# Layer 2 of a two-layer graph attention kernel: GpSimd's values without their wait on VectorE's masks

## The chip, the core and the metric

The kernel runs on one core of a Trainium2 chip (trn2). A core has five engines with an instruction stream each: TensorE (PE in the profile, its weight loads PEld), VectorE (DVE), ScalarE (ACT), GpSimd (POOL) and SyncE (SP, which here issues DMAs). They meet through semaphores alone. The metric is the device time of one execution in microseconds (us), lower is better; a number shown for several executions is their median.

## What is computed

Eight graphs (batches) share one adjacency matrix of 1024 x 1024 nodes, with 128 features a node. Layer 1 is a graph attention with one head, layer 2 one with eight heads of 16 features; each is followed by a residual and a layer norm. The change is in layer 2:

```python
x_proj = jnp.einsum('bnd,hdf->bhnf', x, W)
e_src = jnp.einsum('bhnf,hf->bhn', x_proj, a_src)
e_dst = jnp.einsum('bhnf,hf->bhn', x_proj, a_dst)
e = jax.nn.leaky_relu(e_src[..., :, None] + e_dst[..., None, :], ALPHA)
e = e + (beta * jnp.log(prior + EPS))[:, None, :, :]
e = jnp.where(adj[None, None, :, :] > 0, e, neg_inf)
attn = jax.nn.softmax(e, axis=-1)
h = jnp.einsum('bhij,bhjf->bhif', attn, x_proj)
```

## The kernel before

A leaky relu has two straight pieces, so the exponential of a score is one product of a source term and a destination term on either side of the bend. Layer 2 therefore needs no 1024 x 1024 exponentials: it needs to know for each pair of nodes on which side it lies (a comparison), and two sets of values, one for each side. The kernel works through 64 heads, numbered n = 8b + h for batch b and head h. For each head:

- **Compare** (L583 on ScalarE, L954 on VectorE): the source scores `srow`, broadcast to all partitions, are compared with each partition's destination score in eight instructions of 128 x 1024. A table gives 5 to 7 of them to ScalarE and the remaining 1 to 3 to VectorE. The results go to one of four buffers `C`.
- **Mask** (`mask`, L964, VectorE): one instruction over 128 x 2048 int32 ANDs the shifted comparison with the adjacency `Gt` into one of two buffers `Hm`, and signals `hm_ok`. It waits until TensorE has finished head n-2 (`hd_ps`), which read the same buffer.
- **Values** (`values`, L461, L467, L468, GpSimd): three dependent `tensor_tensor` instructions over 128 x 272 float32. The first multiplies the projected features `xp` by the destination terms `BD`; the other two split off rounding remainders. They fill one of four buffers `V` and signal `V_ok`. The first waits until TensorE has finished head n-4 (`hd_ps`), the last reader of this buffer, and until VectorE has finished mask n-2 (`hm_ok`).
- **Head** (`head`, L1304 to L1308, TensorE): per output tile of 128 nodes, one matmul with `csum`, eight with the mask `Hm` and eight with the negated adjacency `GtN`, all against `V`. It waits for the mask and the values of its own head and for the reduction of head n-2 (`red_ok`), which empties its PSUM accumulator (there are two, in the tiles OUT and HH).
- **Reduce** (`parts`, L993, VectorE): sums three column groups of the accumulator from PSUM into `Sb`.

VectorE's order is written out by hand. In round h of a batch it runs compare h+1, mask h, and the reduction of head h-2; behind these, round 1 has `combine` (L1004 to L1007, four instructions on `Sb`), round 5 `finish1` (statistics of the layer norm, L819 to L823) and round 7 `normalise1` (L1026, eight instructions that read PSUM). Round 8 belongs to head 0 of the next batch. TensorE runs heads 1 to 7 and head 0 of the next batch in a loop body, with the transposes of the batch before behind head 1 and its output projection behind head 3. GpSimd runs `values` for h = 0 to 7 in order and, behind the values of head 7, `rsqrt` (L419, L420) on the statistics of `finish1`; whatever waits there holds the values of the next batch's head 0.

The last reader of `V`'s buffer is head n-4, and mask n-2 itself waits for that same head. So dropping the wait for the mask leaves the order of reads and writes guarded by `hd_ps` alone.

Of the kernel before, what the change touches and what calls it, by code (L numbers as in the profile page):

```python
# [67 lines left out]
def gnn_kernel(nc, x, adj, w0, a0, w1, a_src, a_dst, beta, w_out, out):  # L68
    ctx = ExitStack()
    with ctx:  # L70
# [3 lines left out]
        def sem(name):  # L74
            return ctx.enter_context(nc.semaphore(name))
# [122 lines left out]
        def third(t, w):  # L198
# [43 lines left out]
        V_ok, v_lnk, ccmp_a, ccmp_v, hm_ok, hd_ps, red_ok = [sem(n) for n in  # L242
            ("V_ok", "v_lnk", "ccmp_a", "ccmp_v", "hm_ok", "hd_ps", "red_ok")]
# [12 lines left out]
        def l0_steps(eng, body):  # L256

            body(0, 0, 0)  # L260
            body(1, 1, 0)
            with eng.Fori(0, (BS - 4) // 2) as t:
                body(t * 2 + 2, 0, t + 1)
                body(t * 2 + 3, 1, t + 1)
            body(BS - 2, 0, BS // 2 - 1)
            body(BS - 1, 1, BS // 2 - 1)

        def is_first(b):
            return isinstance(b, int) and b == 0
# [114 lines left out]
        @block.gpsimd  # L384
        def _(pool):
            pool.memset(ident[:], 0.0).then_inc(set_lnk, 1)
            pool.wait_ge(set_lnk, 1)
            pool.affine_select(out=ident[:], in_=ident[:], compare_op=ALU.not_equal, fill=1.0, base=0,
                               pattern=[[-1, P]], channel_multiplier=1).then_inc(set_lnk, 1)
            pool.wait_ge(set_lnk, 2)  # L390
            pool.tensor_copy(identb[:], ident[:])
            pool.memset(ones_sq[:], 1.0)
            pool.memset(lneps[:], LN_EPS)
            pool.memset(mhalf[:], -0.5)
            pool.memset(zeros[:], 0.0)
            pool.memset(tiny[:], 0.0).then_inc(const_ok, 1)
            for q in range(2):
                pool.memset(crow0[q][:], 0.0).then_inc(set_lnk, 1)
            pool.memset(part_rows[:], 0.0).then_inc(set_lnk, 1)
            pool.wait_ge(set_lnk, 5)  # L400
            for k in range(3):
                pool.memset(part_rows[32 * k:32 * k + 1, :], EDGE).then_inc(set_lnk, 1)
                pool.wait_ge(set_lnk, 6 + k)
            for q in range(2):
                pool.memset(crow0[q][0:1, D:D + 1], float(N))
                pool.memset(hA[q][:, :, D:D + 1], 1.0)
            pool.memset(xp[:, :, :, DH:KW], 1.0)
            pool.memset(e_pad[:], 0.0)
            pool.memset(m8T[:], 0.0)
            pool.memset(idle_v[:], 0.0).then_inc(pad_ok, 1)  # L410

            pm = Links(pool, pm_lnk, 2)
            pt = Links(pool, pt_lnk, 1)

            def rsqrt(b):

                pt.begin(b)
                pool.wait_ge(mv1_ok, b + 1)
                pt.link(pool.tensor_tensor(rstd_e[:], mv[:, :, 1], lneps[:], ALU.add))  # L419
                pool.tensor_tensor(rstd[:], rstd_e[:], mhalf[:], ALU.pow).then_inc(rs1_ok, 1)  # L420
                pt.end()

            def rsqrt_shift(b):

                pm.begin(b)
                pool.wait_ge(mv_ok, b + 1)
                if not is_first(b):
                    pool.wait_ge(x1_ok, b)
                pool.tensor_tensor(nmean[:], zeros[:], mv[:, :, 0], ALU.subtract)  # L429
                pm.link(pool.tensor_tensor(rstd_e[:], mv[:, :, 1], lneps[:], ALU.add))  # L430
                pm.link(pool.tensor_tensor(rstd[:], rstd_e[:], mhalf[:], ALU.pow))
                pool.tensor_tensor(nshift[:], nmean[:], rstd[:], ALU.mult).then_inc(rs_ok, 1)
                pm.end()

            pool.memset(csum3[:], 0.0).then_inc(set_lnk, 1)
            pool.wait_ge(set_lnk, 9)
            pool.memset(csum3[0:1, :, VW - 1, 0], float(N)).then_inc(pad_ok, 1)

            def step(b, q, _):
                if not is_first(b):  # L440
                    rsqrt_shift(b - 1)
            l0_steps(pool, step)

            vl = Links(pool, v_lnk, 2)

            def values(b, h):


                n = b * H + h
                vl.begin(n)
                if h == 0:
                    pool.wait_ge(xp_ok, b + 1)
                    pool.wait_ge(bexp_ok, b + 1)
                if not (isinstance(b, int) and n < 4):
                    pool.wait_ge(hd_ps, n - 3)
                if not (isinstance(b, int) and n < 2):
                    pool.wait_ge(hm_ok, n - 1)
                v = V[h % 4]  # L460
                vl.link(pool.tensor_tensor(v[:, :, :, 0].rearrange("p t (k f) -> p t k f", k=2),  # L461
                                           xp[:, :, bass.ds(n, 1), :].to_broadcast([P, NT, 2, KW]),
                                           BD[:, :, bass.ds(n, 1), :].rearrange("p t o k -> p t (o k)").unsqueeze(3)
                                           .to_broadcast([P, NT, 2, KW]), ALU.mult))
                hi = v[:].bitcast(BF16).rearrange("p t f (k u) -> p (t f) k u", u=2)[:, :, :, 1]
                w = v[:].rearrange("p t f k -> p (t f) k")
                vl.link(pool.tensor_tensor(w[:, :, 1], w[:, :, 0], hi[:, :, 0], ALU.subtract))  # L467
                pool.tensor_tensor(w[:, :, 2], w[:, :, 1], hi[:, :, 1], ALU.subtract).then_inc(V_ok, 1)  # L468
                vl.end()

            def l1_batch(b):
                for h in range(H):
                    values(b, h)
                    if is_first(b):
                        if h == T_FINISH:
                            rsqrt_shift(BS - 1)
                    elif h == H - 1:
                        rsqrt(b - 1)
            l1_batch(0)
            with pool.Fori(1, BS) as b:  # L480
                l1_batch(b)

            for g in range(2):
                pt.begin(BS - 1 + g)
                pool.wait_ge(mv1_ok, BS + g)
                pt.link(pool.tensor_tensor(rstd_e[:, 4 * g:4 * g + 4], mv[:, 4 * g:4 * g + 4, 1],
                                           lneps[:, 4 * g:4 * g + 4], ALU.add))
                pool.tensor_tensor(rstd[:, 4 * g:4 * g + 4], rstd_e[:, 4 * g:4 * g + 4],
                                   mhalf[:, 4 * g:4 * g + 4], ALU.pow).then_inc(rs1_ok, 1)
                pt.end()  # L490
# [910 lines left out]
```

## Time and profile before

| | |
|---|---|
| median of 3 executions | 692.84 us (689.46 to 693.65) |
| profiled execution | 693.91 us, span 692.1 us |
| granted TensorE clock, mean | 0.948 |
| busy: DVE, PE, ACT, POOL | 87%, 85%, 82%, 34% of the span |
| layer 2 | from about 245 us (first mask) to the end |

A row of a timeline gives the start, the length and the engine, line, operation and operands of a run of equal instructions (x3: three of them), with idle time of the engine ahead of it in square brackets where there was any. Two successive instructions of VectorE overlap by some 0.08 us in these records. A head's number is not in a row; it follows from counting masks or values, and the text names it.

### The profile page before, as it was taken

How to read it: one execution, taken by the hardware profiler on the slowest of the kernel's cores; microseconds unless marked ns; L12 is line 12 of the kernel's file. 1: busy time of each engine (PE TensorE's matmuls, PEld its weight loads, DVE VectorE, ACT ScalarE, POOL GpSimd, SP SyncE). 2: the span in 40 equal slices, each digit the busy share in tenths (PEclk: the TensorE clock that was granted, in tenths of full speed). 3: DMA queues.
4: the chain of work that ended last, by engine and by line, in shares of the span. 5: the costliest groups of instructions: out<-in, count | busy, mean ns of one | idle time of the engine just before them, and what ended most of it. 6: DMA issues, size and time to landing. Idle time of an engine off the chain costs nothing.

```text
span 692.1 us, 24879 instructions
## 1 busy us (share of the span) xinstructions
PE 587.1 (85%) x10612; PEld 563.9 (81%) x10612; DVE 600.8 (87%) x1018; ACT 564.6 (82%) x651; POOL 238.5 (34%) x270
## 2 busy tenths in 40 slices
PE   3668798998997877687996997997997997997994
PEld 3558798898886777587996997997997997997992
DVE  2975878988997689768999999999999999999974
ACT  3856976786683699749999999999999999899900
POOL 5000301220220219713453453453453453454411
PEclk9989999999998989888999999999999999999997
DMA  6700033023106121143224324224224224224011
GB/s 234 210 1 1 1 92 94 21 73 93 44 20 188 35 94 36 31 154 98 91 74 152 96 96 125 96 97 124 96 97 130 99 88 145 100 84 141 2 39 56
DMA packets 57074, 61.35 MB, mean 89 GB/s; under 512 B 5776, under 2 KB 47760, under 8 KB 56976
## 3 DMA queue, kind: packets, MB, share of 16 engines
q1 hardware_dynamic: 39200, 50.90, 23.3%
q10 hardware_dynamic: 17776, 8.95, 4.7%
q8 instruction: 86, 1.41, 0.8%
q14 instruction: 12, 0.10, 0.0%
HBM read 50.66 MB, written 8.65 MB: 86 GB/s over the span
## 4 chain that ended last, share of the span: by engine, by line
DVE 28%; PE 28%; ACT 26%; issue 13%; DMA 2%; DVEq 1%; SPq 0%; ACTq 0%; POOL 0%
ACT C L583 14%; PE HH L1306 6%; DVE Pt L814 5%; ACT Pt L543 5%; DVE C L954 5%; PE OUT L1306 5%; DVE Hm L964 4%; PE HH L1308 3%; PE OUT L1170 3%; DVE Sb L993 3%; PE OUT L1308 2%; DVE yout L1026 2%; DVE stats L819 1%; DVE xp L866 1%; ACT Rb L535 1%
## 5 line engine op out<-in xcount | busy, mean ns | idle before, releaser
L583 ACT ACTIVATE C<-srow,cmpq 128x1024 uint8<-128x1024 f32 x368 | 384.0, 1134 | 13.5 <-DMA srow<-es_scratch 12.8
L964 DVE SCALAR_TENSOR_TENSOR Hm<-C,Gt 128x2048 int32<-128x2048 int32 x64 | 151.0, 2359 | 11.7 <-PE OUT L1308 8.2
L1306 PE MATMUL HH<-V,Hm 128*128 128x102 bf16 x2048 | 146.0, 215 | 0.0
L1306 PE MATMUL OUT<-V,Hm 128*128 128x102 bf16 x2048 | 144.7, 214 | 0.0
L1170 PE MATMUL OUT<-hA,Pt 128*128 128x129 f32 x1024 | 128.9, 282 | 6.8 <-DVE hp L838 6.8
L1170 PEld LDWEIGHTS OUT<-hA,Pt 128*128 128x128 f32 x1024 | 124.2, 197 | 8.7 <-issue 6.4
L954 DVE TENSOR_SCALAR C<-srow,cmpq 128x1024 uint8<-128x1024 f32 x144 | 126.1, 920 | 4.9 <-DMA srow<-es_scratch 4.7
L461 POOL TENSOR_TENSOR V<-xp,BD 128x272 f32 (+1 forms) x64 | 46.7, 730 | 208.3 <-DVE Hm L964 208.3
L1306 PEld LDWEIGHTS HH<-V,Hm 128*128 128x128 fp8e4 x2048 | 115.1, 100 | 0.1
L1306 PEld LDWEIGHTS OUT<-V,Hm 128*128 128x128 fp8e4 x2048 | 114.0, 99 | 0.2
L1308 PE MATMUL HH<-V,GtN 128*128 128x51 bf16 x2048 | 96.7, 188 | 0.0
L1308 PE MATMUL OUT<-V,GtN 128*128 128x51 bf16 x2048 | 96.0, 187 | 0.0
L814 DVE SCALAR_TENSOR_TENSOR Pt<-Pt,bd,Gt 128x1024 f32<-128x1024 f32 x64 | 78.1, 1273 | 4.6 <-ACT Pt L543 4.3
L1308 PEld LDWEIGHTS HH<-V,GtN 128*128 128x128 fp8e4 x2048 | 80.2, 98 | 0.0
L1308 PEld LDWEIGHTS OUT<-V,GtN 128*128 128x128 fp8e4 x2048 | 79.4, 97 | 0.0
L543 ACT ACTIVATE Pt<-Rb,bd 128x1024 f32<-128x1024 f32 x64 | 75.2, 1234 | 0.4
L429 POOL TENSOR_TENSOR nmean<-zeros,mv 128x8 f32<-128x8 f32 x8 | 7.6, 945 | 196.8 <-DVE mv L823 196.8
L1304 PE MATMUL OUT<-csum,emptyb 128*128 (+1 forms) x256 | 53.6, 210 | 21.7 <-DVE Sb L993 13.3
L1304 PE MATMUL HH<-csum,emptyb 128*128 (+1 forms) x256 | 53.7, 210 | 20.9 <-issue 13.4
L467 POOL TENSOR_TENSOR V<-V 128x272 f32<-128x272 f32 x64 | 65.6, 1026 | 5.0
L468 POOL TENSOR_TENSOR V<-V 128x272 f32<-128x272 f32 x64 | 64.3, 1005 | 5.0
L1304 PEld LDWEIGHTS OUT<-csum,emptyb 128*128 128x128 bf16 x256 | 24.8, 97 | 22.8 <-issue 14.2
(199 smaller groups left out, 729.7 us busy)
## 6 DMA issues: line engine op xcount, KB each, us to landing
srow<-es_scratch SPq DMA_DIRECT2D x64, 512.0 KB, 3.9
xin<-in_x_dram SPq DMA_DIRECT2D x8, 512.0 KB, 6.1
Pt<-in_adj_dram SPq DMA_DIRECT2D x8, 512.0 KB, 5.5
xres<-in_x_dram SPq DMA_DIRECT2D x8, 512.0 KB, 5.3
xres<-x_scratch ACTq DMA_DIRECT2D x8, 512.0 KB, 6.9
x_scratch<-x1b SPq DMA_DIRECT2D x7, 512.0 KB, 3.8
out_dram<-yout ACTq DMA_DIRECT2D x7, 512.0 KB, 3.7
cmpq<-cmps SPq DMA_DIRECT2D x16, 32.0 KB, 3.7
```

The source lines that it names most:

```text
L461: vl.link(pool.tensor_tensor(v[:, :, :, 0].rearrange("p t (k f) -> p t k f", k=2), xp[:, :, bass.ds(n, 1), :].to_broadcast([P, NT, 2, KW]) ...
L467: vl.link(pool.tensor_tensor(w[:, :, 1], w[:, :, 0], hi[:, :, 0], ALU.subtract))
L468: pool.tensor_tensor(w[:, :, 2], w[:, :, 1], hi[:, :, 1], ALU.subtract).then_inc(V_ok, 1)
L543: a.activation(Pt[q][:, c, :], Rb[:], ACT.Relu, scale=bd[q][:, c:c + 1], bias=bd[q][:, 2 * NT + c:2 * NT + c + 1]).then_inc(relu_ok, 1)
L583: last = a.activation(C[h % NC][:, c, :], srow[h % 4][:], ACT.Sigmoid, scale=STEEP, bias=cmpq[h // 4][:, h % 4, 0, c:c + 1])
L814: v.scalar_tensor_tensor(Pt[q][:, c, :], Pt[q][:, c, :], bd[q][:, NT + c:NT + c + 1], Gt[:, c, :].bitcast(U8), ALU.add, ALU.mult).then_inc ...
L954: last = v.tensor_scalar(C[h % NC][:, c, :], srow[h % 4][:], cmpq[h // 4][:, h % 4, 1, c:c + 1], None, ALU.is_gt)
L964: v.scalar_tensor_tensor(Hm[h % 2][:].rearrange("p t n -> p (t n)").bitcast(I32), C[h % NC][:].rearrange("p t n -> p (t n)").bitcast(I32), ...
L1170: mm(o, Pt[q][:, c, t * P:(t + 1) * P], hA[q][:, c, :], start=c == 0, stop=False)
L1304: mm(o, emptyb[:, t * P:(t + 1) * P], csn, start=True, stop=False)
L1306: mm(o, Hm[h % 2][:, c, t * P:(t + 1) * P], hi[:, c, :], start=False, stop=False)
L1308: last = mm(od, GtN[:, c, t * P:(t + 1) * P], hi[:, c, W3 // 2:], start=False, stop=c == NT - 1)
```

## The change

The first instruction of a head's values no longer waits for mask n-2. It keeps the wait for `hd_ps` (its buffer) from head 4 on, and for head 0 of a batch the waits on the projection and on `BD`. Nothing else changes: every engine has the same instructions in the same order.

```diff
@@ -455,8 +455,6 @@
                     pool.wait_ge(bexp_ok, b + 1)
                 if not (isinstance(b, int) and n < 4):
                     pool.wait_ge(hd_ps, n - 3)
-                if not (isinstance(b, int) and n < 2):
-                    pool.wait_ge(hm_ok, n - 1)
                 v = V[h % 4]
                 vl.link(pool.tensor_tensor(v[:, :, :, 0].rearrange("p t (k f) -> p t k f", k=2),
                                            xp[:, :, bass.ds(n, 1), :].to_broadcast([P, NT, 2, KW]),
```

## Rows read from the trace of the kernel before

**Rows 1.** Part 1 of the page: busy us (share of the span) xinstructions.

```profile
PE 587.1 (85%) x10612; PEld 563.9 (81%) x10612; DVE 600.8 (87%) x1018; ACT 564.6 (82%) x651; POOL 238.5 (34%) x270
```

**Rows 2.** Busy by stretch: us, PE, PEld, DVE, ACT, POOL, clock, DMA, GB/s.

```profile
500.00:550.00 50.00, 45.70 (x1115) 45.16 (x1114) 49.49 (x63) 49.03 (x48) 22.77 (x26) 0.97 0.33 109
```

**Rows 3.** Waits from 300 to 692 us: total us, times, longest.

```profile
POOL V L461 <- DVE Hm L964: 190.7, 55, 16.5
...
PE OUT L1304 <- DVE Sb L993: 9.2, 7, 2.5
DVE Hm L964 <- PE OUT L1308: 8.2, 9, 2.1
```

**Rows 4.** Timeline of TensorE: first matmuls of heads 43, 45, 46 and 48.

```profile
544.14 0.20 PE L1304 MATMUL HH<-csum,emptyb 128*128 x1
...
557.90 0.20 PE L1304 MATMUL HH<-csum,emptyb 128*128 x1
...
562.99 0.21 PE L1304 MATMUL OUT<-csum,emptyb 128*128 x1
...
574.45 0.22 PE L1304 MATMUL OUT<-csum,emptyb 128*128 x1 [1.11 <-DVE Sb L993]
```

**Rows 5.** Timeline of VectorE, mask 46 to the reduction of head 46.

```profile
558.20 2.29 DVE L964 SCALAR_TENSOR_TENSOR Hm<-C,Gt 128x2048 int32<-128x2048 int32 x1 [0.27 <-PE OUT L1308]
560.40 1.00 DVE L993 TENSOR_REDUCE Sb<-OUT 128x272 f32<-128x816 f32 x1
561.32 2.88 DVE L954 TENSOR_SCALAR C<-srow,cmpq 128x1024 uint8<-128x1024 f32 x3
564.13 2.28 DVE L964 SCALAR_TENSOR_TENSOR Hm<-C,Gt 128x2048 int32<-128x2048 int32 x1
566.33 0.99 DVE L993 TENSOR_REDUCE Sb<-HH 128x272 f32<-128x816 f32 x1
567.25 1.35 DVE L1026 TENSOR_SCALAR yout<-HH,mv,rstd 128x128 f32<-128x128 f32 x4
568.52 1.35 DVE L1026 TENSOR_SCALAR yout<-OUT,mv,rstd 128x128 f32<-128x128 f32 x4
569.80 1.40 DVE L954 TENSOR_SCALAR C<-srow,cmpq 128x1024 uint8<-128x1024 f32 x2
571.12 2.27 DVE L964 SCALAR_TENSOR_TENSOR Hm<-C,Gt 128x2048 int32<-128x2048 int32 x1
573.32 0.99 DVE L993 TENSOR_REDUCE Sb<-OUT 128x272 f32<-128x816 f32 x1
```

**Rows 6.** Timeline of GpSimd in the same stretch: `rsqrt`, values 48, values 49.

```profile
558.06 1.64 POOL L420 TENSOR_TENSOR rstd<-rstd_e,mhalf 128x8 f32<-128x8 f32 x1
560.70 0.67 POOL L461 TENSOR_TENSOR V<-xp,BD 128x272 f32 x1 [0.99 <-DVE Hm L964]
561.44 1.15 POOL L467 TENSOR_TENSOR V<-V 128x272 f32<-128x272 f32 x1
562.66 0.99 POOL L468 TENSOR_TENSOR V<-V 128x272 f32<-128x272 f32 x1
566.74 0.66 POOL L461 TENSOR_TENSOR V<-xp,BD 128x272 f32 x1 [3.09 <-DVE Hm L964]
...
568.23 0.66 POOL L468 TENSOR_TENSOR V<-V 128x272 f32<-128x272 f32 x1
```

**Rows 7.** Timeline of VectorE near the start of layer 2: compare 5, mask 4.

```profile
270.78 3.13 DVE L954 TENSOR_SCALAR C<-srow,cmpq 128x1024 uint8<-128x1024 f32 x3
273.83 2.75 DVE L964 SCALAR_TENSOR_TENSOR Hm<-C,Gt 128x2048 int32<-128x2048 int32 x1
```

**Rows 8.** Timeline of GpSimd there: the last two instructions of values 4.

```profile
273.44 0.99 POOL L467 TENSOR_TENSOR V<-V 128x272 f32<-128x272 f32 x1
274.52 2.59 POOL L468 TENSOR_TENSOR V<-V 128x272 f32<-128x272 f32 x1
```

**Rows 9.** Timeline of VectorE, compare 45 and mask 44.

```profile
543.65 1.81 DVE L954 TENSOR_SCALAR C<-srow,cmpq 128x1024 uint8<-128x1024 f32 x2
545.38 2.74 DVE L964 SCALAR_TENSOR_TENSOR Hm<-C,Gt 128x2048 int32<-128x2048 int32 x1
```

## Prediction

> **What bounds the kernel now.** I read the page's busy shares first [rows 1]: three engines lie between 82% and 87%, GpSimd at 34%, so no engine's total settles the question, and the waits have to be read inside layer 2. Busy by stretch shows VectorE at 49.49 of 50 us, ScalarE at 49.03, TensorE at 45.70 [rows 2]. The list of waits [rows 3] then shows what the removed wait looks like: GpSimd stood 190.7 us before its values, 55 times, for the mask. That is a large figure that nobody pays for: the values of head 48, for one, end at 563.65 and its head starts at 574.45 [rows 4, 6]. What does cost something is TensorE's wait for a reduction, 9.2 us in 7 times, and VectorE's masks waiting for TensorE, 8.2 us in 9 times. The two engines hold each other.
>
> The timelines give the place. At 558.20 mask 46 starts after 0.27 us of idle time, released by the end of head 44 [rows 5]. From there VectorE runs without a gap to the reduction of head 46, which ends at 574.31 [rows 5], and only then does TensorE start head 48, after 1.11 us of idle time [rows 4]. I call this the **tight stretch**. Elsewhere TensorE goes from head to head, and VectorE's only slack is the 0.27 us. The tight stretch comes once a batch, ahead of heads 16, 24, 32, 40, 48 and 56: six times. A microsecond more on VectorE in it is a microsecond more in the kernel; up to 1.1 us less is gained in full. I count nothing ahead of it, where layer 1 still runs out, nor in the last batch behind head 56; that is a choice.
>
> **What GpSimd costs VectorE today.** Three comparisons in a row take 2.88 us at 561.32, two take 1.40 at 569.80 [rows 5]. The second group met no values instruction: it is 0.66 a comparison plus 0.08 at the end. Three would thus be 2.06, and 2.88 is 0.82 more. The values of head 48 ran beside the three: their second and third instructions took 1.15 and 0.99 instead of 0.67 [rows 6]. So the engines take turns, one of VectorE's, one of GpSimd's. Each GpSimd instruction that gets its turn between two such instructions costs VectorE 0.41 us. I call this a hit. A mask can be hit too: 2.74 instead of 2.28 [rows 5, 9], 0.46. The other way round, a values instruction that meets a running mask takes 2.59 [rows 8] and costs VectorE nothing. The reduction takes 0.99 to 1.00 and `yout` 1.35 a group whether values run beside them or not [rows 5, 6]; both read PSUM. So what values cost depends on what VectorE runs in the 2 to 3 us after their start. Today the mask wait puts that start right behind a mask, where the reduction lies: the first of the three instructions is always free and the other two hit what follows.
>
> The Trainium skill ("SBUF — State Buffer", section "Who interferes with whom") says that VectorE's second SBUF port pair is shared with GpSimd, that whoever starts first holds it for the whole instruction, and that an instruction with two SBUF inputs or in a two-port mode needs it. Turn-taking and the free PSUM readers agree with these rows. Its full hold would make a hit as long as the values instruction, 0.67; the rows show 0.41 to 0.46.
>
> **The change, part by part.** The removed semaphore wait itself costs nothing that a row shows, since GpSimd idles there. What changes is when values start: at the end of head n-4 instead of at the end of mask n-2. In the tight stretch the end of a head becomes visible 0.30 us after the next head's first matmul (557.90 to mask 46 at 558.20 [rows 4, 5]). GpSimd answers a mask's end in 0.21 us (558.20 + 2.29 to 560.70) to 0.33 us (564.13 + 2.28 to 566.74) [rows 5, 6]. I take 0.5 us from the next head's first matmul to a values start. A head lasts 5.1 us (557.90 to 562.99 [rows 4]).
>
> 1. **Values 48.** They may start when head 44 ends, at about 558.4, but `rsqrt` is ahead of them in GpSimd's queue until 559.70 [rows 6]. By then mask 46 runs, so the first instruction waits for its end at 560.49 and is done about 561.0, as the one at 274.52 was 0.5 us after its mask (273.83 + 2.75 to 277.11 [rows 7, 8]). The second runs 561.08 to 561.75 and reaches into the first comparison (561.32). Near the start of the layer that case occurs: compare 5 took 3.13 [rows 7], 0.25 over 2.88, with a values instruction under way at its start. The third instruction hits the second comparison. Cost 0.25 + 0.41 = 0.66 against 0.82: **-0.16 us**.
> 2. **Values 49.** Today they start at 566.74, behind mask 47, and all three run beside the reduction and `yout`: free [rows 5, 6]. Then they may start at 562.99 + 0.5 = 563.5, behind values 48. The third comparison is running; the first instruction gets its turn ahead of mask 47 and hits it, the second waits for the mask, and the rest is free. **+0.46 us**.
> 3. **Values 50.** Today they wait for mask 48 and fall outside the stretch. Then they start at 568.09 + 0.5 = 568.6 (head 47's first matmul is at 562.99 + 5.1). Two of them run beside `yout`, the third at about 570.1, when compare 49 is there (569.80 plus 0.3 from steps 1 and 2). It hits one comparison, **+0.41 us**.
>
> Sum for a batch: -0.16 + 0.46 + 0.41 = +0.71 us; TensorE's idle time before head 48 goes from 1.11 to 1.8. Six times: +4.3 us.
>
> Outside the tight stretch the same overlay gives: values 45 enter compare 44 in its second instruction, hitting one comparison and mask 43, 0.87 for 0.82; values 46 start at 544.14 + 0.5 [rows 4], while the second and last instruction of compare 45 runs (543.65 + 0.66 to 545.05), and hit mask 44 alone, 0.46 for the 0.87 of today (1.81 - 1.40, 2.74 - 2.28 [rows 5, 9]); values 47 like 45, 0.87 for 0.82. Together -0.3 us, absorbed by mask 46's wait for head 44, which goes from 0.27 to about 0.5. If that cover were gone, each tenth would count like one in the tight stretch.
>
> Bounds of the unseen parts: how early GpSimd sees a head's end (0.3 to 0.6 us after the next head's first matmul) decides whether values 49 and 50 hit at all. At best both miss: -0.16 a batch, -1 us, 692. At worst values 49 also hit the third comparison (+0.41), and values 45 and 47 enter in the first comparison and hit two comparisons and a mask, 1.28 each for 0.82; these 0.9 us less the 0.27 of slack and the 0.4 of values 46 come through as 0.2 to 0.3. That is +1.4 a batch, +8 us. I take 4.3, because it is what the positions read above give, with GpSimd's answer taken near the middle of its bounds. Against the profiled execution, 693.91, this is 698.2; that execution was 1.1 above the median 692.84, so against the median it is 697.
>
> **Rivals.**
> - *Nothing moves (693).* GpSimd was off the path and the hits merely change places. For it: values 45 to 48 cost about what they cost before. Against it: values 49 leave the one spot in the tight stretch where they were free. It decides if values 49 slip behind the start of mask 47 (start later than 563.9).
> - *Slower by over 1% (700 to 703).* Place: compare 44 and compare 46. If values 45 and 47 start within the first comparison, each group takes 3.3 instead of 2.88 and its mask 2.74. It decides from 0.3 us of extra VectorE time ahead of mask 46, where the 0.27 us of idle time is used up. With the tight stretch's own +0.71 to +1.1 this is 1.2 to 1.6 a batch, 7 to 10 us. For it: where GpSimd was behind and ran freely this is what happened, 3.13 and then 2.75 [rows 7]. Against it: the ends of heads 41 and 43 come 0.5 us late for it.
> - *A hit costs the whole instruction when values start unaligned.* Price 0.67 a hit from the values' free length [rows 6]: values 48 0.43 + 0.67 against 1.34, values 49 +0.67, values 50 +0.67, so +1.1 a batch and 6.6 us, 699.4. This is what the Trainium skill's page on SBUF, as above, would make of it; the hits seen are all 0.41 or 0.46 [rows 5, 7, 9].
> - *Faster (686 to 690).* If values leave the tight stretch, its 0.82 us of hits goes, and at most the 1.11 us of idle time a batch, 5 to 6.7 us. Against it: `rsqrt` holds values 48 exactly there until mask 46 has started.
>
> **How the numbers follow.** Forecast (+2 to +6.5 us) 0.5; nothing moves 0.2; whole-instruction hits 0.06; slower through compares 44 and 46, 0.16; faster 0.08. About 1%, 6.9 us, is what a measurement of this kernel can tell from no change. The forecast and the second case lie within it, as does most of the third; so same 0.75, slower 0.18, faster 0.07. The range reaches from 690 (values 49 and 50 miss, and a little luck) to 702 (+1.5 a batch).
>
> **What would show it.** In the changed profile: values 48 start about 559.8 with a first instruction over 1 us; compare 48 shrinks from 2.88 to about 2.7; mask 47 grows from 2.28 to 2.74; compare 49 grows from 1.40 to 1.8; TensorE's idle time before heads 16 to 56 is 1.8 each; total waits of TensorE for reductions rise from 9.2 to about 13 us. Wrong if mask 47 stays at 2.28, or if mask 46 no longer waits for TensorE.

## The result and the profile after

| | before | after |
|---|---|---|
| median, 6 executions each | 693.25 us (689.46 to 697.11) | 701.07 us (698.04 to 705.26) |
| ratio | | 1.0121, interval 1.0088 to 1.0153 |
| profiled execution | 693.91 us | 701.92 us |
| its granted clock | 0.948 | 0.933 |

The change makes the kernel slower by 1.2%. The page after, part 1, stands against [rows 1]:

```profile
PE 596.1 (85%) x10612; PEld 571.8 (82%) x10612; DVE 607.4 (87%) x1018; ACT 564.8 (81%) x651; POOL 294.8 (42%) x270
```

The same instructions were busy longer: GpSimd by 56 us, VectorE by 6.6, TensorE by 9.0. An instruction counts as busy while it is held up, so GpSimd's 56 us is standing in the middle of an instruction instead of ahead of it. The waits of the changed kernel from 300 us on (total us, times, longest), against [rows 3]:

```profile
POOL V L459 <- PE HH L1306: 73.1, 25, 9.6
POOL V L459 <- PE OUT L1306: 53.8, 20, 8.8
...
PE OUT L1302 <- DVE Sb L991: 11.8, 7, 1.8
DVE Hm L962 <- PE OUT L1306: 7.5, 8, 2.1
```

GpSimd now waits for heads, no longer for masks, and TensorE waits 11.8 us for reductions instead of 9.2. All line numbers are 2 lower than before. The timeline of VectorE through the same tight stretch, mask 46 to the reduction of head 46, against [rows 5]:

```profile
566.61 2.29 DVE L962 SCALAR_TENSOR_TENSOR Hm<-C,Gt 128x2048 int32<-128x2048 int32 x1 [1.37 <-PE OUT L1306]
568.82 1.00 DVE L991 TENSOR_REDUCE Sb<-OUT 128x272 f32<-128x816 f32 x1
569.74 2.73 DVE L952 TENSOR_SCALAR C<-srow,cmpq 128x1024 uint8<-128x1024 f32 x3
572.39 2.74 DVE L962 SCALAR_TENSOR_TENSOR Hm<-C,Gt 128x2048 int32<-128x2048 int32 x1
...
578.52 1.78 DVE L952 TENSOR_SCALAR C<-srow,cmpq 128x1024 uint8<-128x1024 f32 x2
580.22 2.28 DVE L962 SCALAR_TENSOR_TENSOR Hm<-C,Gt 128x2048 int32<-128x2048 int32 x1
582.42 0.99 DVE L991 TENSOR_REDUCE Sb<-OUT 128x272 f32<-128x816 f32 x1
```

And GpSimd beside it, against [rows 6]: `rsqrt`, then the values of heads 48, 49 and 50.

```profile
565.38 1.64 POOL L420 TENSOR_TENSOR rstd<-rstd_e,mhalf 128x8 f32<-128x8 f32 x1
566.98 2.46 POOL L459 TENSOR_TENSOR V<-xp,BD 128x272 f32 x1
569.51 0.67 POOL L465 TENSOR_TENSOR V<-V 128x272 f32<-128x272 f32 x1
570.26 0.99 POOL L466 TENSOR_TENSOR V<-V 128x272 f32<-128x272 f32 x1
571.85 1.14 POOL L459 TENSOR_TENSOR V<-xp,BD 128x272 f32 x1 [0.59 <-PE HH L1306]
573.07 2.59 POOL L465 TENSOR_TENSOR V<-V 128x272 f32<-128x272 f32 x1
575.74 0.66 POOL L466 TENSOR_TENSOR V<-V 128x272 f32<-128x272 f32 x1
576.94 0.66 POOL L459 TENSOR_TENSOR V<-xp,BD 128x272 f32 x1 [0.54 <-PE OUT L1306]
577.68 0.66 POOL L465 TENSOR_TENSOR V<-V 128x272 f32<-128x272 f32 x1
578.42 0.67 POOL L466 TENSOR_TENSOR V<-V 128x272 f32<-128x272 f32 x1
```

The first instruction of values 48 (566.98) stands through mask 46 and ends 0.54 us after it. The first one of values 49 (571.85) gets its turn just ahead of mask 47 (572.39), which takes 2.74 instead of 2.28. The last one of values 50 (578.42) started 0.1 us before compare 49, which takes 1.78 instead of 1.40. That hit is a near thing. Two batches earlier in the same trace, ahead of head 32, the same instruction started 0.07 us before the comparison, and it was GpSimd that stood: through both comparisons and the mask.

```profile
473.58 4.18 POOL L466 TENSOR_TENSOR V<-V 128x272 f32<-128x272 f32 x1
...
473.65 1.40 DVE L952 TENSOR_SCALAR C<-srow,cmpq 128x1024 uint8<-128x1024 f32 x2
474.97 2.28 DVE L962 SCALAR_TENSOR_TENSOR Hm<-C,Gt 128x2048 int32<-128x2048 int32 x1
```

In the stretch shown first, from the start of mask 46 to the end of the reduction of head 46, it is 16.80 us against 16.11 before. TensorE, first matmuls of heads 40 and 48:

```profile
530.21 0.22 PE L1302 MATMUL OUT<-csum,emptyb 128*128 x1 [1.81 <-DVE Sb L991]
...
583.56 0.22 PE L1302 MATMUL OUT<-csum,emptyb 128*128 x1 [1.80 <-DVE Sb L991]
```

So 1.11 us of idle time [rows 4] became 1.80. One thing is in no row of before. Busy by stretch of the changed kernel over heads 39, 40 and 42 (columns as in [rows 2]):

```profile
523.14:528.39 5.25, 5.25 (x143) 5.15 (x139) 5.25 (x10) 5.25 (x6) 2.00 (x3) 1.00 0.39 103
530.21:536.92 6.71, 6.71 (x136) 6.60 (x136) 6.58 (x6) 6.71 (x8) 1.19 (x2) 0.75 0.48 166
...
547.46:552.72 5.26, 5.26 (x142) 5.26 (x140) 4.74 (x4) 5.06 (x5) 4.04 (x3) 1.00 0.28 103
```

Head 40, the first after a wait of 1.81 us, lasts 6.71 us instead of 5.25, at a granted clock of 0.75 on average (part of it at 1.2 GHz, part at 2.4). The same head of the kernel before:

```profile
523.31:528.56 5.25, 5.25 (x136) 5.14 (x136) 5.25 (x5) 5.25 (x6) 2.07 (x3) 1.00 0.66 229
```

### The profile page after: what moved, and what is told of

The parts are those of the page before. It is cut to its first block, busy times and chain, and to the rows that moved or that the text cites. A ratio compares the mean times of both kernels' runs of the same rounds, so it can differ in the third digit from the quotient of the medians.

```text
span 700.1 us, 24826 instructions
## 1 busy us (share of the span) xinstructions
PE 596.1 (85%) x10612; PEld 571.8 (82%) x10612; DVE 607.4 (87%) x1018; ACT 564.8 (81%) x651; POOL 294.8 (42%) x270
## 4 chain that ended last, share of the span: by engine, by line
PE 33%; DVE 33%; ACT 17%; issue 14%; DMA 2%; DVEq 1%; POOL 1%; SPq 0%; ACTq 0%; POOLq 0%
PE HH L1304 7%; PE OUT L1304 6%; DVE C L952 6%; ACT C L581 5%; DVE Hm L962 5%; ACT Pt L541 5%; DVE Pt L812 5%; DVE Sb L991 4%; PE HH L1306 3%; PE OUT L1306 3%; PE OUT L1168 2%; DVE yout L1024 2%; DVE stats L817 1%; PE HH L1137 1%; DVE xp L864 1%
## 5 line engine op out<-in xcount | busy, mean ns | idle before, releaser
L962 DVE SCALAR_TENSOR_TENSOR Hm<-C,Gt 128x2048 int32<-128x2048 int32 x64 | 157.7, 2465 | 11.2 <-PE OUT L1306 7.5
L1304 PE MATMUL OUT<-V,Hm 128*128 128x102 bf16 x2048 | 146.7, 216 | 0.0
L459 POOL TENSOR_TENSOR V<-xp,BD 128x272 f32 (+1 forms) x64 | 77.0, 1202 | 126.9 <-PE HH L1306 73.1
L1304 PEld LDWEIGHTS OUT<-V,Hm 128*128 128x128 fp8e4 x2048 | 115.6, 100 | 0.2
L466 POOL TENSOR_TENSOR V<-V 128x272 f32<-128x272 f32 x64 | 78.2, 1222 | 5.0
L465 POOL TENSOR_TENSOR V<-V 128x272 f32<-128x272 f32 x64 | 76.1, 1189 | 5.0
```

Source lines behind the costliest of these rows:

```text
L962: v.scalar_tensor_tensor(Hm[h % 2][:].rearrange("p t n -> p (t n)").bitcast(I32), C[h % NC][:].rearrange("p t n -> p (t n)").bitcast(I32), ...
L1304: mm(o, Hm[h % 2][:, c, t * P:(t + 1) * P], hi[:, c, :], start=False, stop=False)
```

## The experiments

The table has one row a trace; before_again, before_third and after_third are single executions. "Tight stretch" is its length in us from the start of its first mask to the end of its last reduction. "Waits" is TensorE's idle time ahead of heads 16, 24, 32, 40, 48 and 56 summed, "drawn out" how many of these six heads lasted 6.7 us, "layer 2" the time from the first mask to the end of head 63, all from its one trace. Ratios are against the kernel before on the same chip.

| kernel | median us | ratio (interval) | tight stretch | waits | drawn out | layer 2 |
|---|---|---|---|---|---|---|
| before | 693.25 | | 16.12 | 6.7 | 0 | 430.5 |
| before_again | 692.15 | | 16.12 | 6.7 | 0 | 430.2 |
| before_third | 698.70 | | 16.12 | 6.7 | 0 | 431.6 |
| after | 701.07 | 1.0121 (1.0088 to 1.0153) | 16.2 to 16.8 | 10.3 | 2 | 436.3 |
| after_again | 702.04 | 1.0136 (1.0079 to 1.0193) | 16.2 to 16.8 | 9.7 | 2 | 436.8 |
| after_third | 701.11 | | 16.4 to 16.8 | 9.7 | 1 | 436.6 |
| drop_12 | 697.59 | 1.0081 (1.0047 to 1.0116) | 16.81 | 10.9 | 3 | 434.7 |
| keep_12 | 702.58 | 1.0136 (1.0096 to 1.0177) | 16.0 to 16.2 | 8.1 | 0 | 439.0 |
| tiny_before | 685.40 | 0.9865 (0.9822 to 0.9908) | 15.3 | 1.9 | 0 | 422.8 |
| tiny_after | 684.67 | 0.9839 (0.9769 to 0.9908) | 15.3 | 1.5 | 0 | 421.6 |
| pad_035 | 698.47 | 1.0041 (1.0007 to 1.0074) | 16.5, once 17.0 | 9.5 | 1 | 434.5 |
| pad_070 | 696.97 | 1.0044 (1.0013 to 1.0075) | 16.81 | 11.0 | 2 | 435.5 |
| split_01 | 690.13 | 0.9950 (0.9917 to 0.9984) | 15.3 | 1.6 | 0 | 428.0 |
| later_01 | 692.15 | 0.9983 (0.9956 to 1.0009) | 15.3 | 1.7 | 0 | 430.6 |

**The same kernels again.** A second and a third trace of each.

> The kernel before, unchanged, for a second trace. In the changed kernel's trace the first values start 2.65 us later than before (228.12 against 225.47), ahead of anything the change touches. If that is spread between executions, this trace puts the first values anywhere from 225 to 228 and the time moves with it. If it belonged to the change, this trace would show 225.5 again. The six waits of TensorE ahead of heads 16 to 56 should be 1.1 us each and no such head slow.

> The changed kernel, unchanged, for a second trace. Theory A (hits in the tight stretch plus what the longer wait does to TensorE's clock): about 1.8 us of waiting ahead of most of heads 16 to 56 in this trace too, and some of these heads last 6.7 us instead of 5.25 at a granted clock that has fallen; time 700 to 702. Rival B (the clock fell by chance in one execution): no slow head among them, 697 to 698.

> The changed kernel once more, for a third trace. Open is why the first values started at 228.1 and 225.9 us in its two traces, against 225.5 and 225.2 in the kernel before. If that is spread, it lies anywhere between 225 and 228 here; if it belongs to the change, at 226 or more. From the first mask to the end of head 63 it takes 436 to 437 us, with 9.5 to 10.5 us of TensorE waiting ahead of heads 16 to 56 and one to three of them slow.

> The kernel before once more: first values at 225 to 228 if spread, at 225.0 to 225.6 if the changed kernel starts them later; 430 to 431 us from the first mask to the end of head 63, 6.7 us of TensorE waiting ahead of heads 16 to 56, none of them slow.

The changed kernel's later start, 228.1 us for its first values, is spread: the unchanged kernel's third trace has 228.4. Nothing of it belongs to the change. Layer 2 alone repeats well: 430.2 to 431.6 before, 436.3 to 436.8 after, 5.8 us apart in the mean. Rival B falls, since all three traces of the changed kernel have one or two drawn-out heads among the six and none of the unchanged kernel has one.

**Part of the change alone, and the rest of it.**

```diff
 # drop_12, from the kernel before; keep_12 has "h in (1, 2) and ..."
-                if not (isinstance(b, int) and n < 2):
+                if h not in (1, 2) and not (isinstance(b, int) and n < 2):
                     pool.wait_ge(hm_ok, n - 1)
```

> The kernel before with the wait dropped for h = 1 and 2 alone: two of eight values a batch start early. Theory A: hits on mask 47 and compare 49 appear (2.74 and about 1.8 us), compare 48 keeps its 2.88; the tight stretch is 16.12 + 0.46 + 0.41 = 17.0 us, TensorE waits 1.9 to 2.0 us ahead of heads 16 to 56; time 698 to 702, all of the loss or more. Rival C: 694 to 696, a quarter of it.

> The changed kernel with the wait for the mask put back for h = 1 and 2 alone, so values 49 and 50 of each batch's pattern stay where they were and all others start early. Theory A: mask 47 is back at 2.28 us, compare 49 at 1.40; the tight stretch is 16.0 us against 16.8 and TensorE waits 0.95 to 1.1 us ahead of each of heads 16 to 56; the whole loss is gone, 692 to 694. Rival C (the loss comes from the hits of the other values, spread over the batch): 697 to 700.

drop_12 put the expected two hits into the tight stretch. Its VectorE, compare 48, mask 47 and compare 49:

```profile
566.23 2.88 DVE L954 TENSOR_SCALAR C<-srow,cmpq 128x1024 uint8<-128x1024 f32 x3
569.03 2.74 DVE L964 SCALAR_TENSOR_TENSOR Hm<-C,Gt 128x2048 int32<-128x2048 int32 x1
...
575.16 1.63 DVE L954 TENSOR_SCALAR C<-srow,cmpq 128x1024 uint8<-128x1024 f32 x2
```

Compare 48 keeps its 2.88 and mask 47 takes 2.74, as expected. Compare 49 takes 1.63 and not 1.8, since the last of values 50 starts 0.24 us ahead of it, so the stretch is 16.81 and not 17.0. Two of eight values give all of the wait, 1.81 us at each of the six heads. The time, 697.6, lies just under the 698 to 702 expected; with 0.8% it is some two thirds of the loss. Rival C's quarter is below its interval.

keep_12 missed: 692 to 694 was expected, 702.6 measured. With values 49 and 50 where they were, the loss is as large as ever, by another way. Its VectorE around mask 46, and TensorE at head 48:

```profile
563.71 2.28 DVE L964 SCALAR_TENSOR_TENSOR Hm<-C,Gt 128x2048 int32<-128x2048 int32 x1
565.91 1.00 DVE L993 TENSOR_REDUCE Sb<-OUT 128x272 f32<-128x816 f32 x1
566.82 2.48 DVE L954 TENSOR_SCALAR C<-srow,cmpq 128x1024 uint8<-128x1024 f32 x3
569.22 2.74 DVE L964 SCALAR_TENSOR_TENSOR Hm<-C,Gt 128x2048 int32<-128x2048 int32 x1
```

```profile
580.02 0.22 PE L1304 MATMUL OUT<-csum,emptyb 128*128 x1 [1.45 <-DVE Sb L993]
```

Ahead of heads 32 to 56 mask 46 no longer has idle time: VectorE comes late to it. Nor is mask 47 back at 2.28 in these four stretches. Ahead of head 48 `rsqrt` ends at 568.27, and a values instruction behind it gets its turn ahead of mask 47 (569.22). In layer 2 the kernel loses 8.3 us against the mean of before. Only 1.4 of it lies ahead of the six heads; TensorE now also waits 0.5 to 1.2 us ahead of heads 27, 35, 42, 43 and 51, 4.2 in all, and 3.7 instead of 2.5 ahead of head 58. I added up what comparisons, masks and `combine` took over their free lengths (0.74, 2.28, 1.22) between one tight stretch and the next. Ahead of heads 24 to 56 it is 3.4 to 3.8 us a batch in the kernel before, 3.2 to 4.6 in the changed one and 2.5 to 3.0 in drop_12; in keep_12 it is 5.1 to 6.2 ahead of heads 32 to 56. Held back until mask 48, values 50 run there in one go with values 51 and 52 (579.3 to 590.7 us), and the 0.27 us of slack cannot take what they cost. My reading, from these sums, is that the cover that my prediction relied on outside the tight stretch was there only because values 49 and 50 had left those groups.

**The hits taken away.**

```diff
 # tiny_before; tiny_after is the same without the wait for hm_ok
+                T = NT if isinstance(b, int) and n < 4 else 1
+                F = KW if T == NT else 4
+                m = NT * VW if T == NT else 8
 # the three instructions work on [:, 0:T], 0:F and w[:, 0:m, ...]
```

> The kernel before, with the three values instructions of heads 4 to 63 cut to a few elements (most of V keeps what an earlier head left; the output is not the reference's). Every wait stands as before. Theory A: nothing is left to hit VectorE, so comparisons take 0.74 each, masks 2.28, the tight stretch 15.3 us, TensorE waits 0.3 us ahead of heads 16 to 56; 687 to 689.

> The changed kernel with the same cut (output not the reference's). Theory A: without hits it does not matter when values start, so this takes what the one with the waits takes, 687 to 689. Rival C (the removed wait costs something besides hits, in the order of semaphores or on TensorE): 3 us or more above it.

Both kernels compute only a few elements of each head's values from head 4 on, so what they return is not the layer's result. VectorE of tiny_after, mask 46, compare 48 and mask 47:

```profile
557.73 2.29 DVE L965 SCALAR_TENSOR_TENSOR Hm<-C,Gt 128x2048 int32<-128x2048 int32 x1 [2.11 <-PE OUT L1309]
...
560.86 2.07 DVE L955 TENSOR_SCALAR C<-srow,cmpq 128x1024 uint8<-128x1024 f32 x3
562.84 2.29 DVE L965 SCALAR_TENSOR_TENSOR Hm<-C,Gt 128x2048 int32<-128x2048 int32 x1
```

Both orders end at 685 us, 2 us below what I expected, with overlapping intervals. Four executions of each cannot tell less than some 5 us apart, but layer 2 is not longer without the wait either (421.6 against 422.8). So without hits no run shows that it matters when values start, and the change works through them; rival C of this pair falls. In layer 2 taking the hits away gives the kernel before 8 us (430.8 to 422.8) and the changed one 15 (436.6 to 421.6). Part of both is the clock: head 58 lasts 5.25 us and not 6.70 in each, and of the heads behind the loop's turn one and two last 5.27 and not 6.7.

**The longer wait without any hit.** Two kernels delay VectorE in the tight stretch by an instruction that meets nobody.

```diff
 # pad_070; pad_035 reduces emptyb[:, 0:280]
                             normalise1(b - 1)
+                            v.tensor_reduce(pad_v[:], emptyb[:, 0:600], AX.X, ALU.max)
```

> The kernel before with one more VectorE instruction behind yout in round 7 (a reduction of 280 elements to a scratch tile, about 0.3 to 0.4 us, one input): the tight stretch grows by that, no values are moved. TensorE waits 1.4 to 1.5 us ahead of heads 16 to 56. Theory A with the clock term: heads 16 to 56 keep their 5.25 us as the ones did that waited 1.41 us in the changed kernel; 695 to 696. If the clock falls for any longer wait: up to 3 us more.

> The same with 600 elements, about 0.65 to 0.75 us. TensorE waits 1.8 us ahead of heads 16 to 56, as in the changed kernel, without a hit more. Theory A with the clock term: two or three of these heads last 6.7 us at a fallen clock; 699 to 702, the changed kernel's time. Without a clock term: 697 to 698, no slow head among them.

pad_070, the added instruction in VectorE's timeline, and TensorE at head 48:

```profile
573.39 0.77 DVE L1061 TENSOR_REDUCE pad_v<-emptyb 128x1 f32<-128x600 bf16 x1
```

```profile
578.74 0.22 PE L1306 MATMUL OUT<-csum,emptyb 128*128 x1 [1.83 <-DVE Sb L994]
```

Its busy by stretch over heads 40 and 48 (window ends read to 0.05 us):

```profile
526.70:531.90 5.20, 5.19 (x136) 5.13 (x136) 5.20 (x5) 5.20 (x6) 2.02 (x2) 1.00 0.44 168
578.70:585.40 6.70, 6.66 (x136) 6.59 (x136) 6.57 (x6) 6.70 (x7) 3.40 (x4) 0.75 0.38 140
```

Comparisons and masks are those of before, and yet two of six heads are drawn out. So the fallen clock follows TensorE's longer wait and not the values. It does not follow every time: heads 40 and 48 here waited 1.84 and 1.83 and only the second is drawn out. In pad_035 five of the six heads waited 1.5 us and kept their 5.25; the one that is drawn out, head 40, had waited 1.98, as mask 47 was hit there (2.75).

What a drawn-out head costs can be read between the batches of one trace. From the start of head 48 to that of head 56 pad_070 takes 53.31 us, from head 40 to head 48, with the same waits at both ends, 52.03; in the changed kernel it is 53.35 behind the drawn-out head 40 and 52.07 behind head 48. In layer 2 pad_070 loses 4.7 us against the mean of before, near the changed kernel's 5.8. Head 58 takes 1.5 us off that: it waited 2.46 us as before, but lasted 5.23 and not 6.70. The executions show less than the 699 to 702 that I expected: 0.4%, and the end of the interval, 0.75%, is below the 0.88% at which that of the change begins. pad_035's median lies above its 695 to 696. So the clock term is shown by the traces, its mean size over executions is not settled, and the longer wait alone, without moved values, is not shown to make the whole of the loss.

**Turning the reading into a gain.** If hits in the tight stretch cost in full, values should run there only beside PSUM readers.

```diff
 # split_01, from the kernel before
+                if h == 0 and not is_first(b):
+                    pool.wait_ge(hm_ok, n)
                 vl.link(pool.tensor_tensor(w[:, :, 1], w[:, :, 0], hi[:, :, 0], ALU.subtract))
+                if h == 1 and not is_first(b):
+                    pool.wait_ge(hm_ok, n)
                 pool.tensor_tensor(w[:, :, 2], w[:, :, 1], hi[:, :, 1], ALU.subtract).then_inc(V_ok, 1)
 # later_01, from the kernel before
-                    pool.wait_ge(hm_ok, n - 1)
+                    pool.wait_ge(hm_ok, n if h < 2 else n - 1)
```

> The kernel before with two waits more instead of one less: for h = 0 the second values instruction waits for mask n-1, for h = 1 the third one does. The tight stretch then holds one values instruction behind mask 46 (beside the reduction) and four behind mask 47 (beside the reduction and yout), none between comparisons. Theory A: compare 48 falls from 2.88 to 2.06, the tight stretch from 16.12 to 15.3; one instruction more lies in the rest of the batch and costs 0.4 to 0.5 there, about what mask 46's idle time covers; TensorE waits 0.3 to 0.5 us ahead of heads 16 to 56 instead of 1.1; 688 to 690. Rival D (the rest of the batch has no room, as in the kernel with the wait put back for h = 1 and 2): mask 46 has no idle time, TensorE waits 1 us or more, 693 to 696.

> The kernel before with the wait of h = 0 and 1 one mask later (mask n-1), whole values instead of single instructions. Theory A: the tight stretch also falls to 15.3 us, but three instructions more lie in the rest of the batch and cost 0.5 to 0.9 us, more than mask 46's idle time covers; TensorE waits 0.6 to 0.9 us; 690 to 692. Rival D: 693 to 696.

split_01 in the tight stretch, compare 48 on VectorE and head 48 on TensorE:

```profile
560.21 2.07 DVE L958 TENSOR_SCALAR C<-srow,cmpq 128x1024 uint8<-128x1024 f32 x3
```

```profile
572.53 0.22 PE L1308 MATMUL OUT<-csum,emptyb 128*128 x1 [0.31 <-DVE Sb L997]
```

It is faster than the kernel before by 0.5% (0.2 to 0.8), the only one of these kernels that does all the work and is; its 690.1 is at the upper end of the 688 to 690 expected. TensorE's six waits fell by 5.1 us and layer 2 by 2.8: TensorE's pause at the turn of its loop, ahead of heads 25 to 49, grew from 3.1 to 3.6 us to 3.5 to 4.1. Of the 2.8 us in this one trace 1.5 is head 58, which lasted 5.25 us and not 6.70 behind a wait of 2.34; the gain of 0.5% rests on the executions. later_01 also has 0.31 us at head 48 and gains nothing that the interval shows (692.2 for 690 to 692 expected). TensorE waits instead 0.2 to 0.6 us ahead of heads 27, 35, 43 and 51, and mask 46 has only 0.1 us of idle time left.

## Why the prediction was right or wrong

The time, 701.07, lies in the range of 690 to 702, near its upper end and 4 us above the forecast of 697. It is on the side that I gave 0.18. That the range held is in part luck: one term came out smaller than forecast, and one that I had not seen came on top.

- **What bounds the kernel.** Right. The loop between VectorE's tight stretch and TensorE's heads 16 to 56 is where the time went; removing 190.7 us of GpSimd's waiting gained nothing, and GpSimd was never needed earlier.
- **Values 48.** Forecast -0.16; compare 48 took 2.73 for 2.88, -0.15. They started at 566.98, behind `rsqrt` and inside mask 46, as forecast, with a first instruction of 2.46 us.
- **Values 49.** Forecast +0.46; mask 47 took 2.74 for 2.28, in all 18 tight stretches of three traces.
- **Values 50.** Forecast +0.41; compare 49 took 1.78 for 1.40, +0.38. Together +0.69 for a forecast of +0.71. But this hit was a tie. GpSimd started values 50 0.44 us after the next head's first matmul, where I took 0.5, and in 16 of 18 tight stretches their third instruction fell 0.07 to 0.10 us ahead of the comparison. It hit in 10 of the 18.
- **Six times, +4.3 us.** Too much on this term: I took the hit of values 50 as certain. In the other 8 stretches an instruction of values 50, started 0.07 to 0.08 us ahead of compare 49, stood 4.2 us until mask 48 was done; compare 49 took its free 1.40, and the wait was 1.4 to 1.6 us and not 1.8. Over the three traces the six waits grew by 3.2 us (9.9 against 6.7). All waits for reductions on OUT came to 11.8 us in the first trace, for about 13 forecast.
- **"The engines take turns."** Right between the comparisons of [rows 5, 6], and not a rule: in those 8 stretches GpSimd got no turn in two comparisons and a mask.
- **The step that failed** is the sentence "A microsecond more on VectorE in it is a microsecond more in the kernel". It can be more: a wait of 1.8 us instead of 1.1 was followed in 5 of 10 cases, over the three traces of the changed kernel, by a head of 6.71 us instead of 5.25. That is 1.46 us each, 2.4 us a run in the mean, and 3.2 + 2.4 = 5.6 of the 5.8 us that layer 2 lost. The sum is one of means and no account of a single trace: the first has 3.5 + 2.9 for 5.5 lost, the third 3.0 + 1.5 for 5.9, and drop_12 4.1 + 4.4 for 3.9. What it leaves out is mainly the loop's turn and head 58. In the three traces of before, head 58 waits 2.5 us and lasts 6.7. Where head 56 was drawn out, in the first trace of the changed kernel and in drop_12, it waits 1.55 and 0.36 and lasts 5.25, so that from the start of head 56 to the end of head 63 it is 48.6 and 47.6 us for 49.7 before. In the other two traces of the changed kernel it is 50.4. In the last batch the drawn-out head came with a gain, and in the batches ahead of it with a loss. I had the pattern in the trace of before, where head 41, behind the pause at the loop's turn, lasts 6.56 us, and did not look at it.
- **Outside the tight stretch.** The forecast that mask 46's idle time covers the rest held: ahead of heads 24 to 56 it is 0.2 to 1.4 us in the changed kernel. Ahead of head 16, where I counted nothing, it is gone in two of three traces; I had named that as a sign of being wrong. That it would hold for any order was not claimed, and keep_12 shows that it does not.
- **Hits as long as a whole values instruction** (the Trainium skill, "SBUF — State Buffer", "Who interferes with whom", taken literally). Not seen: 0.38 to 0.46 each. That one engine's instruction makes the other's wait agrees with every row above. Who comes first cannot be told from the recorded starts to a tenth of a microsecond: in 8 stretches the values instruction's record begins 0.07 to 0.08 us ahead of the comparison's, and it was the one that waited.
- **Slower through compares 44 and 46.** Not what happened, though the time came out in that rival's range of 700 to 703. A right total would have been for the wrong reason.

The layer's 5.8 us are a little under the 7.8 between the medians, whose interval begins at 6.1; the profiled executions of the three traces differ by 6.3 in the mean (701.2 against 694.9). What lies outside layer 2 I did not settle.

## What to carry to other kernels

A wait on an idle engine may be what keeps its work out of another's way. Before removing one, lay the new start times over the timeline of the engine that it was seen to hold up and count how many instructions change from meeting nothing to meeting one. Where a start falls within a tenth of a microsecond of the other engine's, reckon with both orders. Price the hits only where that engine is waited for, and check the cover everywhere else: work that leaves one place lands in another. And when the end is a longer wait of TensorE, look at how long the first heads after its existing waits last.

## What was not expected of the hardware

- TensorE's granted clock fell after waits that are 0.7 us longer. Of the heads 16 to 56, none was drawn out after 1.1 us (18 in three traces of before) or after 1.4 to 1.6 us (8 in three of after), and none of 11 after 0.95 to 1.6 us in keep_12 and pad_035. After 1.80 to 1.82 us 5 of 10 were in the changed kernel, 3 of 6 in drop_12, 2 of 6 after 1.82 to 1.84 in pad_070, and the one after 1.98 in pad_035. Even longer waits do not always do it: behind the pause at the loop's turn (3.0 to 5.3 us) 66 of 70 heads lasted 6.47 us or more, in 14 traces. Why one and not the next is open.
- A hit costs VectorE about 0.4 us although the values instruction lasts 0.67 alone. One that was under way when a comparison was due cost less: 0.26 of compare 48's 2.73 us in the changed kernel (2.73 - 2.06 - 0.41).
- A values instruction of 0.67 us can stand for 4.2 us: through two comparisons and a mask, without a turn between them. It happened to those that started 0.07 to 0.08 us ahead of compare 49; those that started 0.08 to 0.10 us ahead got their turn. What decides is not shown.
